# A non-local block on one core: which quads are moved as single squares, in what order, and where two loads of g stand

### What does this kernel compute?

```python
x_theta = conv1x1(x, w1, b1).reshape(B, -1, 128)   # reshaped, not transposed
x_phi   = conv1x1(x, w2, b2).reshape(B, 128, -1)
x_g     = conv1x1(x, w3, b3).reshape(B, -1, 128)
att = softmax(einsum('bnc,bcm->bnm', x_theta, x_phi), axis=-1)   # 2304 x 2304
y   = einsum('bnm,bmc->bnc', att, x_g).reshape(B, 128, H, W)
return x + conv1x1(y, w4, b4)
```

### What does the change do?

Single squares come from quads 0 and 2 instead of 0 and 1, joint ones from quads 1 and 3 instead of 2 and 3. Within each kind the source changes between the lower and the upper half of the partitions from one DMA to the next, and so does the destination. The ticks at which ScalarE issues its squares stay as they were, and so do the number and the sizes of the DMAs. In the last step of an image both loads of g now stand behind all of the squares.

```diff
-    ALONE = 2
-    MOVES = (QUADS + ALONE) * QUADS
+    ALONE = [(0, 0), (2, 2), (0, 1), (2, 3), (0, 2), (2, 0), (0, 3), (2, 1)]
+    JOINT = [(r + 1, (b + 1) % QUADS) for r, b in ALONE]
+    MOVES = 2 * len(ALONE) + len(JOINT)
-    MOVE_AT = {max(TURN_AT) + 2: [(0, 0), (0, 1)]} | {max(TURN_AT) + 3 + i: [divmod(i + 2, QUADS)] for i in range(6)}
+    MOVE_AT = {max(TURN_AT) + 2: ALONE[:2]} | {max(TURN_AT) + 1 + i: [ALONE[i]] for i in range(2, len(ALONE))}
...
             def move_first(steps_before, s):
                 sp.wait_ge(span_turned, MOVED * PARTS * steps_before + PARTS)
-                for r in range(ALONE):
-                    for b in range(QUADS):
-                        sp.dma_start(...)   # block 0, quad r to quad b
+                for r, b in ALONE:
+                    sp.dma_start(...)       # the same
             def move_both(steps_before, s):
                 sp.wait_ge(span_turned, MOVED * PARTS * (steps_before + 1))
-                for r in range(ALONE, QUADS):
-                    for b in range(QUADS):
-                        sp.dma_start(...)   # both blocks, quad r to quad b
+                for r, b in JOINT:
+                    sp.dma_start(...)       # the same
...
                     move_first(STEPS * n + s + 1, (s + 1) % STEPS)
+                    move_both(STEPS * n + s + 1, (s + 1) % STEPS)
                     if s == STEPS - 1:
                         load_g(n + 1, 0)
-                    move_both(STEPS * n + s + 1, (s + 1) % STEPS)
-                    if s == STEPS - 1:
                         load_g(n + 1, 1)
```

More of the change, by code:

```diff
@@ L89, in nonlocal_block @@
     TURN_AT = {4 + q * PARTS + k: (q, k) for q in range(MOVED) for k in range(PARTS)}
-    ALONE = 2
-    MOVES = (QUADS + ALONE) * QUADS
+    ALONE = [(0, 0), (2, 2), (0, 1), (2, 3), (0, 2), (2, 0), (0, 3), (2, 1)]
+    JOINT = [(r + 1, (b + 1) % QUADS) for r, b in ALONE]
+    assert sorted(ALONE + JOINT) == [(r, b) for r in range(QUADS) for b in range(QUADS)]
+    MOVES = 2 * len(ALONE) + len(JOINT)
     X_AT = (3, 5)
-    MOVE_AT = {max(TURN_AT) + 2: [(0, 0), (0, 1)]} | {max(TURN_AT) + 3 + i: [divmod(i + 2, QUADS)] for i in range(6)}
-    assert sum(MOVE_AT.values(), []) == [(r, b) for r in range(ALONE) for b in range(QUADS)] and max(MOVE_AT) < BLOCKS
+    MOVE_AT = {max(TURN_AT) + 2: ALONE[:2]} | {max(TURN_AT) + 1 + i: [ALONE[i]] for i in range(2, len(ALONE))}
+    assert sum(MOVE_AT.values(), []) == ALONE and max(MOVE_AT) < BLOCKS
     FIRST_PROJ = [(c, part) for c in range(STEPS)
@@ L276, in move_first @@
                 sp.wait_ge(span_turned, MOVED * PARTS * steps_before + PARTS)
-                for r in range(ALONE):
-                    for b in range(QUADS):
-                        sp.dma_start(prob[b * QUAD:(b + 1) * QUAD, s % 2, 0, r * BLOCKS * QUAD:(r + 1) * BLOCKS * QUAD],
-                                     quads[r * QUAD:(r + 1) * QUAD, 0, b, :, :].rearrange("p t a -> p (t a)")
-                                     ).then_inc(block_moved, 16)
+                for r, b in ALONE:
+                    sp.dma_start(prob[b * QUAD:(b + 1) * QUAD, s % 2, 0, r * BLOCKS * QUAD:(r + 1) * BLOCKS * QUAD],
+                                 quads[r * QUAD:(r + 1) * QUAD, 0, b, :, :].rearrange("p t a -> p (t a)")
+                                 ).then_inc(block_moved, 16)
             def move_both(steps_before, s):
                 sp.wait_ge(span_turned, MOVED * PARTS * (steps_before + 1))
-                for r in range(ALONE, QUADS):
-                    for b in range(QUADS):
-                        sp.dma_start(prob[b * QUAD:(b + 1) * QUAD, s % 2, 0:MOVED, r * BLOCKS * QUAD:(r + 1) * BLOCKS * QUAD],
-                                     quads[r * QUAD:(r + 1) * QUAD, :, b, :, :].rearrange("p q t a -> p q (t a)")
-                                     ).then_inc(block_moved, 16)
+                for r, b in JOINT:
+                    sp.dma_start(prob[b * QUAD:(b + 1) * QUAD, s % 2, 0:MOVED, r * BLOCKS * QUAD:(r + 1) * BLOCKS * QUAD],
+                                 quads[r * QUAD:(r + 1) * QUAD, :, b, :, :].rearrange("p q t a -> p q (t a)")
+                                 ).then_inc(block_moved, 16)
             def store_g(n, c, first=False):
```

### Where does the old version spend its time?

How to read it: one execution, slowest core, us unless ns; L and a number is a source line. 1 busy time by engine, 2 the same in 40 slices (tenths; PEclk the granted TensorE clock), 3 DMA queues, 4 the chain that set the end, 5 groups by cost and what they waited for, 6 DMA issues and landing times.

```text
span 1341.7 us, 23234 instructions
## 1 busy us (share of the span) xinstructions
PE 1272.0 (95%) x7632; PEld 1232.3 (92%) x7632; DVE 1032.0 (77%) x2266; ACT 892.1 (66%) x2024; POOL 799.0 (60%) x616
## 2 busy tenths in 40 slices
PE   7699999999999998999989999999999999999996
PEld 7699989999889998999989999899988999888995
DVE  6777788778877788787877877788777877887783
ACT  4566666767666676677666766676657676676674
POOL 2267565666656766567656667466575675744444
PEclk9899999999999999999999999999999999999999
DMA  5656547664486445855557556566656566366444
GB/s 158 156 143 186 154 107 206 165 183 119 119 222 189 131 131 134 242 142 137 157 136 220 140 152 174 146 172 165 157 159 177 141 183 172 107 176 149 123 112 113
DMA packets 134678, 209.79 MB, mean 156 GB/s; under 512 B 22944, under 2 KB 79264, under 8 KB 134560
## 3 DMA queue, kind: packets, MB, share of 16 engines
q1 hardware_dynamic: 102368, 160.76, 45.3%
q10 hardware_dynamic: 32192, 47.54, 12.4%
HBM read 57.21 MB, written 37.75 MB: 71 GB/s over the span
## 4 chain that ended last, share of the span: by engine, by line
PE 61%; DVE 17%; POOL 8%; DMA 4%; SPq 4%; ACT 3%; issue 3%; ACTq 1%
PE ps_s L435 10%; PE ps_s L437 9%; PE ps_s L436 9%; DVE quads L800 8%; PE ps_y L435 8%; PE ps_y L437 7%; PE ps_y L436 7%; DVE prob L771 6%; PE ps_t L557 4%; POOL pt_lo L414 4%; POOL phi_lo L396 3%; PE ps_s L443 3%; DMA prob<-quads 3%; SPq L288 2%; DVE pt_lo L793 2%
## 5 line engine op out<-in xcount | busy, mean ns | idle before, releaser
L414 POOL TENSOR_TENSOR pt_lo<-prob,pt_hi 128x512 fp32r<-128x512 f32 x432 | 555.8, 1293 | 417.9 <-ACT pt_hi L710 417.5
L771 DVE TENSOR_SCALAR_CACHE_REDUCE prob<-ps_s 128x768 f32<-128x768 f32 x432 | 407.9, 947 | 131.0 <-POOL pt_lo L414 69.3
L634 ACT ACTIVATE prob<-prob,neg_max 128x768 f32<-128x768 f32 x432 | 401.8, 930 | 16.6 <-DVE neg_max L777 14.3
L435 PE MATMUL ps_y<-pt_hi,g 128*128 128x384 f32 x864 | 333.4, 386 | 37.3 <-POOL pt_lo L414 27.9
L706 ACT ACTIVATE pt_hi<-ps_t 128x256 fp32r<-128x256 f32 x432 | 164.7, 381 | 286.6 <-PE ps_t L557 160.8
L710 ACT ACTIVATE pt_hi<-prob 128x512 fp32r<-128x512 f32 x432 | 272.0, 630 | 99.2 <-DMA prob<-quads 99.1
L435 PE MATMUL ps_s<-phi_hi,th_hi 128*128 128x384 f32 x864 | 298.9, 346 | 10.7 <-DVE prob L771 9.3
L437 PE MATMUL ps_y<-pt_hi,g 128*128 128x384 f32 x864 | 295.3, 342 | 0.0
L436 PE MATMUL ps_y<-pt_lo,g 128*128 128x384 f32 x864 | 294.7, 341 | 0.0
L436 PE MATMUL ps_s<-phi_lo,th_hi 128*128 128x384 f32 x864 | 292.1, 338 | 0.0
L437 PE MATMUL ps_s<-phi_hi,th_lo 128*128 128x384 f32 x864 | 291.4, 337 | 0.0
(11 more groups left out here) (90 smaller groups left out, 1345.4 us busy)
## 6 DMA issues: line engine op xcount, KB each, us to landing
prob<-quads SPq DMA_DIRECT2D x384, 144.0 KB, 3.8
prob<-quads SPq DMA_DIRECT2D x384, 72.0 KB, 2.0
prob<-quads ACTq DMA_DIRECT2D x384, 72.0 KB, 3.7
xc<-x SPq DMA_DIRECT2D x48, 384.0 KB, 5.3
g_rows<-g_stage SPq DMA_DIRECT2D x48, 384.0 KB, 4.4
g<-g_rows SPq DMA_DIRECT2D x48, 384.0 KB, 7.0
res<-x SPq DMA_DIRECT2D x48, 384.0 KB, 5.0
out<-res ACTq DMA_DIRECT2D x47, 384.0 KB, 3.3
```

The costliest lines, as they stand in the source:

```text
L414: nc.gpsimd.tensor_tensor(ring_moved(pt_lo, k), moved_pair(s, k), ring_moved(pt_hi, k).bitcast(F32), ALU.subtract).then_inc(lo0_ready, 1)
L435: nc.tensor.matmul(dst, w_pair[0], x_pair[0], start=begin, stop=False)
L634: nc.scalar.activation(prob[:, s % 2, q, cols], prob[:, s % 2, q, cols], ACT.Exp, bias=neg_max[:, s % 2, q:q + 1], accum_out=part_sum[:, s ...
L771: nc.vector.tensor_scalar(prob[:, s % 2, q, part * 2 * UNIT:(part + 1) * 2 * UNIT].rearrange("p (u c) -> p u c", u=2), ps_s[:, at:at + 2, ...
```

### How fast was the old version?

| | |
|---|---|
| median of 3 runs | 1340.39 us (1339.84 to 1340.87) |
| profiled execution | 1343.5 us, span 1341.7 us |
| TensorE busy | 1272.0 us (95%) |
| VectorE busy | 1032.0 us (77%) |
| ScalarE busy | 892.1 us (66%) |
| GpSimd busy | 799.0 us (60%) |
| DMA | 209.79 MB, mean 156 GB/s |
| single squares, SyncE's queue | 384 of 72.0 KB, 2.0 us from issue to landing |
| single squares, ScalarE's queue | 384 of 72.0 KB, 3.7 us |
| joint squares, SyncE's queue | 384 of 144.0 KB, 3.8 us |
| loads of g | 48 of 384.0 KB, 7.0 us |

### What did the forecast say?

TensorE was taken to set the time, busy 1272.0 of 1341.7 us, so only its idle time could be won. Gains of 3.8 us at image ends and 2.8 us from order sum to 6.6 us: 1334 us, 8 in 10 between 1325 and 1343.

### Did it help?

About level: a run takes 0.42% less time than it did.

| | before | after |
|---|---|---|
| median of 10 runs each | 1340.63 us (1339.53 to 1345.07) | 1336.44 us (1333.06 to 1338.07) |
| ratio | | 0.9958, 95% interval 0.9946 to 0.9970 |
| profiled execution, span | 1343.5 us, 1341.7 us | 1336.7 us, 1334.9 us |

The change makes the kernel faster by 0.42%. The medians lie 4.2 us apart.

What follows compares the result with a forecast made beforehand.

Steps and rivals of the forecast that it cites:

- a gain from the place of the loads of g: At seven image ends, moving a 384 KB load behind the squares shortens the chain about 2 us; TensorE gains 3.8 us.
- one from the order of the squares: In the weighted sum's waits for GpSimd's split, the new order of squares saves TensorE a tenth of 27.9 us: 2.8 us.
- the load of g stands in the way: At image ends, a 384 KB load between the two kinds of squares takes 0.51 us of issue and 1.6 us of transfer.
- 6.39 us to the last landing: At an image end, the last square was said to land 6.39 us after its issue ends.
- the order of the squares changes their rate by some tenths of a microsecond a step: In each step's squares, a small gain in rate, some tenths of a microsecond up to 1 us, TensorE seeing part.
- where TensorE would see that rate: In TensorE's 27.9 us of waits for GpSimd's split of the moved squares, a tenth was to go: 2.8 us.
- the two gains: Over the whole kernel, 3.8 us at the image ends and 2.8 us for the squares' order, summed to 6.6 us.
- which neighbours were in each other's way: In SyncE's queue, the first eight squares all read quads 0 and 1 in sequence; rate changes only if such neighbours conflict.
- The way to slower: Joint squares beside ScalarE's in the same half lower the rate; TensorE waits 6 us more, 1346 us; chance of slower 0.15.

### Why was the prediction right, and where its steps were wrong?

The time of 1336.44 us lies in the forecast range of 1325 to 1343 us and the direction is the one forecast; of the forecast gain of 6.6 us, 4.2 us came by the medians. That the total fits is in part luck: the prediction added a gain from the place of the loads of g, 3.8 us, and one from the order of the squares, 2.8 us, and the second came about in another way than forecast and does not add to the first.

**Main cause.** At the end of an image TensorE had to wait because the squares (the DMAs that carry the transposed probabilities between the quarters of the partitions) landed late, and each part of the change makes them land early enough by itself. The squares' landing, from VectorE's last transpose to ScalarE's first split, fell from 12.39 to 9.78 us there, and TensorE's waits for ScalarE's copy of y, 3.8 us in six waits, vanished. In the trace of before, TensorE waits for it only for what the landing exceeds 11.86 us by. Matmul by matmul, the trace of before lost 5.9 us at the image ends against that of after, of 6.7 us in all. The experiments bear it out: with the loads of g put behind the squares alone the landing was 10.19 us and the ratio 0.9971; with the order of the squares changed alone it was 11.07 us and 0.9958; with destinations swapped inside each half of the partitions it was 11.80 us, and with two loads of g ahead of the joint squares (the ones that move both blocks) 12.32 us, and neither gained (1.0001 and 1.0011).

**Right: the load of g stands in the way, and TensorE sees only part of it.** The prediction shortened the landing by about 2 us and gave TensorE 3.8 us over all image ends. Moving the loads alone shortened it by 2.2 us (12.39 to 10.19) and the time by 3.8 us (1343.27 to 1339.43). The prediction counted 6.39 us to the last landing from the end of the last square's issue; they run from its start, at 700.88 us, and its sum does not use them.

The Trainium skill, DMA: Bandwidth & Descriptors, section "Queues, rings and completion order", says that each DMA engine takes turns between the queues that have work, and that it takes up the descriptors of one queue in their order. The traces agree on the order: in the kernel before, with the load ahead of the joint squares, the last packet of SyncE's squares ended 11.4 us after the last transpose at the image ends, and with only the loads put behind, 9.0 us.

**Right: the order of the squares changes their rate by some tenths of a microsecond a step.** ScalarE waited 32.6 us less for squares in 48 steps. Of this 17.6 us fell at the seven image ends (3.86 to 1.35 us each), where the place of the loads acts too; the rest, 15.0 us over 41 steps, is the order's, 0.4 us each.

**Wrong: where TensorE would see that rate.** The prediction gave the order a tenth of TensorE's 27.9 us of waits for GpSimd's low part, 2.8 us. They stayed: 27.4 us after, 27.5 us with the order alone. In an ordinary step the squares were not what TensorE waited for (outside the image ends, the first step and the start, TensorE took 0.5 us more after than before), so the 0.4 us were slack for ScalarE. The order acts at the image ends, on the same waits that the place of the load removes, and in the first step of the kernel, where TensorE waited 3.0 to 3.9 us in the four traces of the kernels with the changed order or with joint destinations turned to the other half, and 4.5 to 5.7 us in the other four.

**Wrong: the two gains were added.** The loads put behind alone gave 0.9971, the order alone 0.9958, both together 0.9958. Six short waits of 1.2 us at most are used up by either part.

**Wrong: which neighbours were in each other's way.** The prediction pointed to SyncE's first eight squares, which read quads 0 and 1 one after the other. Those took 2.0 us to landing before and after. What was slow were the joint squares and ScalarE's squares side by side: both queues walked through the destinations 0, 1, 2, 3, and by the packet records their packets in flight together went to the same half of the partitions in 71% of the cases (29% with the turn by two below). Turning the joint destinations by two, and changing nothing else, gave 0.9963 and took SyncE's queue from 45.3% to 43.4% of the engines' span; swapping them inside each half gave, on another chip, 1.0001 and 45.0%. In the changed kernel itself the sources alternate between the halves too, so how much of its gain is the destinations' is not shown.

The Trainium skill, SBUF — State Buffer, section "Door 1: The DMA port swizzle (why `[64,N]` ≈ `[32,N]`)", says that partitions 32 apart lie behind the same DMA port and partitions 64 apart behind different ones. The two runs agree: with the joint destinations moved by 32 partitions inside their half the kernel gained nothing (1.0001), with them moved by 64 it gained 0.37%.

**The way to slower did not come.** The prediction let joint squares from quads 1 and 3 beside single ones from 0 and 2 lower the rate. While both queues moved squares at an image end, the rate rose from 217 to 251 GB/s with the engines full in both (228 to 241 over the joint squares of all seven).

**Left open.** Whether the sources' halves matter as well was not tried. How much the image ends cost in a typical execution isn't known, since each kernel has one trace: that of the kernel before was 2.9 us slower than its median, and with the destinations swapped inside a half, on another chip, the trace showed 0.5 us of these waits instead of 3.8 while the time was that of the kernel before on that chip. The turn by two and the swap were not run on the same chip. The order alone seems to gain more than the place of the loads alone (0.9958 and 0.9971), which would suit the 1 to 2 us in the first step, but the intervals overlap.

### What carries over to other kernels?

Before adding up two gains, look whether they shorten the same wait: find by how much the late thing exceeds what the engine that sets the end can bear, and count only that. When two DMA queues move data inside the on-chip memory at the same time, try sending what is in flight to different halves of the partitions: here a turn of one queue's destinations gave 0.37% with the same bytes and DMAs. In a queue that delivers something urgent, put loads that are needed later behind it; here that alone made the squares land 2.2 us earlier.

### What was not expected of the hardware?

- Busy DMA engines do not carry a fixed rate: at the same image end, full in all cases (1.00 to 1.07), they moved 217 GB/s before, 251 after and 271 with both loads of g ahead, with squares of the same shape. Over all seven image ends the joint squares ran at 228, 241 and 261 GB/s.
- A second load of 384 KB ahead of the joint squares left the landing where it was (12.39 and 12.32 us), though SyncE issued the squares later.
- When only the joint destinations were moved, the half made a difference and not the quad: 0.9963 for the other half against 1.0001 for the other quad in the same half, each against the kernel before on its own chip.
